# Two first-part sums and two unread matmuls moved in between the last part's inputs of the scan

**Profile.** How to read it: one execution, slowest core, us unless ns; L and a number is a source line. 1 busy time by engine, 2 the same in 40 slices (tenths; PEclk the granted TensorE clock), 3 DMA queues, 4 the chain that set the end, 5 groups by cost and what they waited for, 6 DMA issues and landing times.

```text
span 162.0 us, 3535 instructions; the slowest of 8 cores (158.5 to 162.0 us)
## 1 busy us (share of the span) xinstructions
PE 145.8 (90%) x979; PEld 129.7 (80%) x979; DVE 95.4 (59%) x226; ACT 76.8 (47%) x217; POOL 62.3 (38%) x88
## 2 busy tenths in 40 slices
PE   5852999899999999999999998899999689999882
PEld 5742898798898999999989997798969568788561
DVE  1273654859538538649537439379666579761471
ACT  3133058875646745544543566495015789400110
POOL 5055034670400300000013589984657999500000
PEclk9965599999999999999999999999999985559999
DMA  2999999800000000000000070000000260000000
GB/s 72 222 272 293 344 319 241 172 5 0 4 0 0 6 0 0 4 4 0 0 4 0 10 251 4 2 0 2 4 0 0 53 214 0 0 0 0 4 4 16
DMA packets 6289, 10.23 MB, mean 63 GB/s; under 512 B 925, under 2 KB 3902, under 8 KB 6142
## 3 DMA queue, kind: packets, MB, share of 16 engines
q1 hardware_dynamic: 6270, 10.00, 22.0%
HBM read 9.92 MB, written 0.08 MB: 62 GB/s over the span
## 4 chain that ended last, share of the span: by engine, by line
PE 67%; POOL 8%; issue 7%; DVE 5%; DMA 5%; SPq 3%; ACT 2%; POOLq 1%; DVEq 0%; ACTq 0%
PE bank L1323 11%; PE bank L1480 9%; PE bank L1304 7%; PE bank L1325 5%; DMA decay<-wq 5%; PE bank L1283 4%; PE bank L1374 4%; POOL decay L417 3%; PE bank L1286 3%; PE bank L1292 3%; PE bank L1289 3%; PE bank L1293 3%; PE bank L1458 2%; POOL rows L423 2%; PE bank L1357 2%
## 5 line engine op out<-in xcount | busy, mean ns | idle before, releaser
L1323 PE MATMUL bank<-rows,ptH 128*128 128x386 f32 (+1 forms) x104 | 34.0, 378 | 0.7 <-DVE qpL L949 0.7
L726 ACT ACTIVATE ptH<-bank 128x384 fp32r<-128x384 f32 (+1 forms) x32 | 16.4, 518 | 21.2 <-PE bank L1304 21.1
L1325 PE MATMUL bank<-rows,ptL 128*128 128x194 f32 (+1 forms) x104 | 26.2, 252 | 0.0
L963 DVE TENSOR_REDUCE cmax<-bank 128x1 f32<-128x384 f32 (+2 forms) x32 | 18.1, 566 | 13.7 <-PE bank L1293 13.5
L974 DVE TENSOR_TENSOR ptL<-bank,ptH 128x384 fp32r<-128x384 f32 (+1 forms) x32 | 18.7, 586 | 11.7 <-ACT ptH L726 11.6
L1080 DVE TENSOR_TENSOR_SCAN state<-decay,bank 128x512 f32<-128x512 f32 x16 | 18.9, 1212 | 4.7 <-PE bank L1461 2.7
L1323 PEld LDWEIGHTS bank<-rows,ptH 128*128 128x128 f32 (+1 forms) x104 | 19.6, 189 | 1.1 <-issue 0.9
L1480 PE MATMUL bank<-decay,ident 128*128 128x256 f32 x62 | 20.1, 473 | 0.0
L1325 PEld LDWEIGHTS bank<-rows,ptL 128*128 128x128 f32 (+1 forms) x104 | 19.9, 191 | 0.0
L718 ACT ACTIVATE prob<-bank,nmax 128x384 f32<-128x384 f32 (+2 forms) x32 | 17.3, 593 | 0.7 <-DVE nmax L967 0.6
L1304 PE MATMUL bank<-ident,prob 128*128 128x128 f32 (+1 forms) x104 | 16.6, 275 | 0.0
(11 more groups left out here) (250 smaller groups left out, 279.0 us busy)
## 6 DMA issues: line engine op xcount, KB each, us to landing
decay<-wq SPq DMA_DIRECT2D x4, 256.0 KB, 8.1
decay<-wk SPq DMA_DIRECT2D x4, 256.0 KB, 8.4
wo_s<-wo SPq DMA_DIRECT2D x1, 1024.0 KB, 8.8
bcr<-bc_scratch SPq DMA_DIRECT2D x2, 512.0 KB, 4.2
ct<-bc_scratch SPq DMA_DIRECT2D x2, 512.0 KB, 4.3
state<-ctxT SPq DMA_DIRECT2D x4, 192.0 KB, 6.1
bcr<-ctx SPq DMA_DIRECT2D x2, 288.0 KB, 9.7
state<-ctxT SPq DMA_DIRECT2D x2, 256.0 KB, 5.4
```

The source lines that it names most:

```text
L726: act.activation(ptH[i % PT_BUFS][:, 0:n, :], pt_of(t, g)[:, 0:n * P].rearrange("p (n q) -> p n q", n=n), ACT.Copy).then_inc(s_ptH, 1)
L963: ins = dve.tensor_reduce(cmax[:, t % 2, c:c + 1], bank[c][:, 0:n], AX.X, ALU.max)
L1323: pe.matmul(o_of(t)[:, 0:RW], ptH[i % PT_BUFS][0:m, k, :], rows[0:m, k0 + k, :], start=k0 + k == 0, stop=False)
L1325: last = pe.matmul(o_of(t)[:, 0:RH], ptL[i % PT_BUFS][0:m, k, :], rows[0:m, k0 + k, 0:RH], start=False, stop=k0 + k == KT - 1)
```

**Starting point.**

| what | us |
|---|---|
| time, median of 3 runs | 164.19 (164.10 to 164.26) |
| the profiled execution's own time | 163.72 |
| its span on the slowest core, core 4 | 162.0 |
| span of the eight cores | 158.5 to 162.0 |
| granted clock of TensorE over the span, by core | 0.926 to 0.968 |
| busy in the span of core 4: TensorE / VectorE / ScalarE / GpSimd | 145.8 / 95.4 / 76.8 / 62.3 |
| share of TensorE in the chain that ended last | 67% |

**Computes.**

```python
dt_seq = delta            # softplus, (64 steps, 256 channels)
x_seq = xn                # RMS norm of the residual stream
def step(h, inp):
    dt, bt, ct, xt = inp
    dA = jnp.exp(dt[..., None] * A)
    h = dA * h + dt[..., None] * bt[:, None, :] * xt[..., None]   # decay * state + u
    y = jnp.einsum('mdn,mn->md', h, ct)                           # gate by C, sum over 64 states
    return (h, y)
h0 = jnp.zeros((M, Dm, STATE), dtype=x.dtype)
_, ys = jax.lax.scan(step, h0, (dt_seq, b_seq, c_seq, x_seq))
...
return jnp.einsum('bld,od->blo', y + x * D, out_proj_w)
```

**Patch.** The helper for unread matmuls takes a bank, and reads the weights wo in place of wdT, in all its uses. In the program of TensorE one such matmul now stands ahead of the transposes of dt\*x, behind a wait for the last scan of part 0 (it was the last reader of bank 3), and one behind the fifth sum. Sums 6 and 7 of part 0 stand behind the second and the fourth u of the last part; they stood behind the fifth and the seventh.

```diff
-            def keep_warm(count):
+            def keep_warm(count, b=misc):
 
                 for _ in range(count):
-                    pe.matmul(misc[:, 0:DM], ident[:], wdT[:, 0, :], start=True, stop=True)
+                    pe.matmul(b[:, 0:DM], ident[:], wo[:, 0, :], start=True, stop=True)
 
             def tail(p, name, i):
                 n = PARTS[p][1]
@@ -1595,15 +1595,19 @@
             tail(LAST, "fw", 0)
             tail(0, "reduce", 3)
             tail(0, "reduce", 4)
+            pe.wait_ge(s_scan[0], NCH[0])
+            keep_warm(1, bank[3])
             tail(LAST, "dtx_cols", 0)
             tail(0, "reduce", 5)
-            for i in range(U_BANKS):
+            keep_warm(1, bank[3])
+            tail(LAST, "u", 0)
+            tail(LAST, "u", 1)
+            tail(0, "reduce", 6)
+            tail(LAST, "u", 2)
+            tail(LAST, "u", 3)
+            tail(0, "reduce", 7)
+            for i in range(4, 8):
                 tail(LAST, "u", i)
-            tail(0, "reduce", 6)
-            tail(LAST, "u", 5)
-            tail(LAST, "u", 6)
-            tail(0, "reduce", 7)
-            tail(LAST, "u", 7)
             tail(LAST, "rows", 0)
```

**After the run.** Run time went down by 3.0%.

| what | before | after |
|---|---|---|
| time, median, us | 164.14 (164.03 to 164.26) | 159.14 (158.81 to 160.04) |
| ratio, 95% interval | | 0.9704 (0.9664 to 0.9744) |
| span of the slowest core in the profiled execution, us | 162.0 (core 4) | 157.5 (core 6) |
| spans of the eight cores, us | 158.5 to 162.0 | 155.5 to 157.5 |
| busy on the slowest core, TensorE / VectorE, us | 145.8 / 95.4 | 141.2 / 95.2 |

The kernel is 5.0 us faster; 159.6 us was predicted, with a range of 158.6 to 162.4 us. Of all the executions told of here, two of the kernel before (178.1 and 178.2 us) and one of the kernel with the new order alone (727.7 us, the one traced, whose cores 0, 1, 6 and 7 took 446 to 726 us and cannot be read) ran slow for a reason that no run shows, and are left out of the medians.

What follows compares the result with a forecast made beforehand. TensorE's clock was taken to bound the kernel where the change acts. At full clock the last sums end 4.9 us earlier: 164.19 less 4.9 gives 159.3, plus a little for a core losing its clock: 159.6 us, range 158.6 to 162.4.

Steps and rivals of the forecast that it cites:

- The forecast of time and size: Slowest core: sums end near 145.9 us against 150.78, 4.9 us less; 164.19 less 4.9 gives 159.3, predicted 159.6 us.
- What sets the end instead: ScalarE's decays end at 139.59 us, last scan near 140.9, first gate near 141.5, four full-clock chunks near 145.9.
- What makes the clock fall: Around dt*x TensorE is busy 1.20 of 2.00 us, then its clock falls 1.00 to 0.59; filling waits should hold it.
- The fifth u's wait for its seed: Sums 6 and 7 move into this wait, so TensorE has hardly a pause from 127 to 136 us.
- The last sums before the change: At low clock one chunk takes 2.05 us against 1.03; the last four run at half speed, ending at 150.78 us.
- The way to the other side: Clock falls anyway, while TensorE waits for gates; last four chunks at half speed; about 164.6 us; same 0.07, slower 0.07.

**Why the prediction was right, and where its cause was wrong.**

The main cause of the 5.0 us: TensorE keeps its full granted clock between about 130 and 146 us, because one chunk of sums, two matmuls of 256 columns, now stands behind the second u of the last part (the inputs of its scan, built by TensorE) and one behind the fourth. Before, all eight cores fell from 1.00 to 0.50, that is from 2.4 to 1.2 GHz, and stayed low for 10.2 us (six cores) or 13.65 us (two, the slowest ones). With the change none does. With the same two chunks replaced there by unread matmuls of their size, and the sums left late, the kernel took 159.08 us beside 164.44.

- *The forecast of time and size.* 159.6 us was predicted and 159.14 us measured. At full clock the last sums of the slowest core were to end 4.9 us earlier. From the first u to VectorE's last sum the slowest core needed 21.1 us before, and every core needs 16.0 us after, 5.1 us less.
- *What sets the end instead.* Predicted: ScalarE's last decay, then the last scan, four gates at 0.62 us, and four chunks of sums at full rate. The last scan now waits 1.25 us for ScalarE where it had waited 1.08 us for TensorE, and the last sums begin 0.14 us behind the first gate. This step held. It is also why the unread matmuls cost nothing that shows.
- *What makes the clock fall.* This step failed. The prediction took TensorE's pauses for the cause: the low busy time of 1.20 of 2.00 us around dt\*x, the product that the u are built from, which the two unread matmuls fill, and the wait of the fifth u for its seed, the state of the part before, which sums 6 and 7 fill. With the two unread matmuls alone, in the old order, the kernel took 163.99 us beside 163.96 (ratio 0.999, 0.9953 to 1.0027), though some single cores seem to have kept their clock. With sums 6 and 7 moved alone it took 159.64 us (0.9737, 0.9685 to 0.9788), with the same 1.20 us of busy time and the clock at 1.00. The forecast time did not depend on this, since the change makes both parts at once; that it came true for another reason than the one given is luck.
- *The fifth u's wait for its seed.* This wait is not what costs: in the run with the unread matmuls alone, one core kept the clock, waited 0.63 us for the seed, and still needed only the same 16.0 us, where the core beside it, whose clock fell, needed 19.9 us. Nor is the wait needed for a fall: before the change core 0 had lost its clock at 130.94 us and core 5 at 130.32, while their fifth u stood waiting only from about 132.0 and 131.2 us.
- *The last sums before the change.* The prediction had the four last chunks at half speed before, which is a misreading: on the slowest core the clock was back at 1.00 at 146.00 us, and the last three chunks took 2.84 us, as they do after the change. What the low clock cost was lateness. TensorE worked off the u and the sums ahead so slowly that these three began at 147.94 us, 4.4 us behind the end of the last gate (143.57 us); after the change they begin at 143.41 us, ahead of its end (143.99 us).
- *The way to the other side.* The clock was to fall anyway in the waits for the gates. It did not: after the change TensorE pauses 0.43 us ahead of the fifth of the last sums and the clock stays at 1.00 on all cores.

What the order of before does, then, is to put five u in a row behind the waits around dt\*x. Here the trace's busy time misleads. This is core 5 before the change, in the timeline, weight loads (PEld) and matmuls (PE):

```profile
128.49 0.19 PEld L1458 LDWEIGHTS bank<-rows 96*128 96x128 f32 x1
128.53 0.47 PE L1458 MATMUL bank<-rows 96*128 96x512 f32 x1
128.62 0.41 PEld L1461 LDWEIGHTS bank<-oraw,ident 128*128 128x128 f32 x2
128.84 0.29 PE L1461 MATMUL bank<-oraw,ident 128*128 128x16 f32 x2
129.06 0.19 PEld L1458 LDWEIGHTS bank<-rows 96*128 96x128 f32 x1
...
130.41 0.76 PE L1458 MATMUL bank<-rows 96*128 96x512 f32 x1
```

A u takes 0.57 us from start to start, and its three weight loads take 0.19 and 0.41 us, together 0.60: the loads fill it. The row of 0.76 us is the first at the lower clock, ahead of the wait for the seed. That this row of u is what lets the clock fall is what the runs together suggest, since two chunks of plain matmuls among them, whether read or not, end the falls in the traces, and since with both chunks behind the fourth u three of eight cores still fell there. That it is the weight loads has only been argued: no run changed the u themselves, and the loads are as dense where the clock held (1.78 of 2.00 us from 132 to 134 us, slowest core after the change, against 1.62 before the fall). Nor was it tried whether one of the two chunks would do.

The Trainium skill bears on this in "TensorE: Matmul & The Clock Gate", section "A second HAM failure mode: psum-queue depth-cycling": short pauses between groups of matmuls can make the clock swing between its two levels. The trace agrees as far as it goes: the clock fell before the change with no wait of TensorE longer than 0.80 us. But with unread matmuls in its two longest waits just ahead, 0.61 and 0.80 us, the time stayed as it was, so these pauses alone do not explain the fall. The same page's section "HAM oscillation — how this bites in real kernels" has the clock fall in a long wait for data between groups of matmuls; no such wait stood ahead of this fall.

How long the clock stays low matters as much as whether it falls. With both sums behind the fourth u it fell on three cores, came back after 3.4 us, and the kernel took 159.22 us beside 164.44 (0.9685, 0.9637 to 0.9734): the low spell ended while the scans still had ScalarE's last decay to wait for. What keeps it low for 10 us or more in the old order stays open; busy time does not tell, as TensorE shows 2.00 of 2.00 us there.

**What to carry to other kernels.**

When the granted clock falls, test each suspected gap by itself. The gap with the least busy time just ahead of the fall was not what had to be filled here; a row of short matmuls with many weight loads, nearly full by the trace, was where plain matmuls helped. Work that is ready and not urgent, such as sums with an early input, fills such a row at no extra cost, and unread matmuls of the same size do as well (159.08 us) where no engine waits for TensorE. Compare cores of one execution by the length of the stretch from its first instruction: a core that keeps its clock gives the price of the clock without another kernel.

**What the runs showed of the hardware.**

- The clock can fall with TensorE busy 1.86 us of the 2.00 us before (core 4 before the change, window 130 to 132), and can stay at full with 1.63 of 2.00 (core 6 after it). The busy share of the trace does not rank the two.
- The same program loses its clock on one core and keeps it on another in the same execution: with the unread matmuls alone seven cores fell, between 131.9 and 134.2 us, and one did not. In the three traces in which cores fell there, the falls lie 2.2 to 3.7 us behind the start of the first u, not at one instruction.
- At half clock the matmul of a u takes 0.77 or 0.99 us where it takes 0.47 or 0.59, and a chunk of the sums 2.05 us where it takes 1.03. From the first u to the last sum over the bank, low spells of 10.2 us made the stretch 3.2 to 3.9 us longer than the 16.0 us of a core that keeps its clock, of 13.65 us 5.1 to 5.3 us, and of 3.4 us not at all.
